# The last unit's candidate in two chunks of rows, its sums in PSUM, and statistics from PSUM

**Trace summary.** One profiled execution on the slowest core, in us unless ns is written; L12 is line 12 of the kernel. 1 busy time (PEld: TensorE's weight loads), 2 busy tenths in 40 slices (PEclk: granted clock), 3 DMA queues, 4 the chain that ended last, 5 costly groups with the idle time before them and its releaser, 6 DMA issues.

```text
span 940.9 us, 11675 instructions
## 1 busy us (share of the span) xinstructions
PE 925.7 (98%) x4098; PEld 766.7 (81%) x4098; DVE 814.3 (87%) x1366; ACT 471.8 (50%) x794; POOL 30.9 (3%) x37
## 2 busy tenths in 40 slices
PE   9999999999999999999999999999999999999994
PEld 7888888888888888888888888888888888888883
DVE  6888899888998889978898888988889888898877
ACT  5544555455544554455445554555445544554443
POOL 2000000000000000000000000000000000000005
PEclk9999999999999999999999999999999999999997
DMA  6321232223222321233113412242123321231111
GB/s 203 89 68 45 54 81 89 68 68 80 52 89 67 97 59 45 89 86 92 45 45 99 121 48 45 46 132 89 45 45 83 117 67 45 65 92 45 45 36 54
DMA packets 67360, 68.90 MB, mean 73 GB/s; under 512 B 5264, under 2 KB 62608, under 8 KB 67344
## 3 DMA queue, kind: packets, MB, share of 16 engines
q1 hardware_dynamic: 67184, 68.70, 26.6%
q0 software_dynamic: 160, 0.01, 0.0%
HBM read 19.40 MB, written 8.39 MB: 30 GB/s over the span
## 4 chain that ended last, share of the span: by engine, by line
PE 97%; POOL 1%; DMA 1%; issue 1%; DVE 1%; ACT 0%; POOLq 0%; SPq 0%; DVEq 0%
PE bank L415 32%; PE bank L413 32%; PE bank L414 32%; DMA adj_in<-in_adj_dram 1%; PE bank L449 0%; POOL hT L404 0%; POOL x_mixed L401 0%; DVE rh_lo L855 0%; POOL rstd L389 0%; POOLq L101 0%; DVE y L827 0%; DVE bank L847 0%; ACT r_sb L595 0%; ACT z_sb L607 0%; DVE rh L851 0%
## 5 line engine op out<-in xcount | busy, mean ns | idle before, releaser
L547 ACT CAST aT_hi<-bank 128x512 fp32r<-128x512 f32 x96 | 56.5, 589 | 198.7 <-PE bank L415 198.7
L413 PE MATMUL bank<-adjT_hi,nat_hi 128*128 128x512 f32 x384 | 149.5, 389 | 0.0
L415 PE MATMUL bank<-adjT_hi,nat_lo 128*128 128x512 f32 x384 | 149.4, 389 | 0.0
L414 PE MATMUL bank<-adjT_lo,nat_hi 128*128 128x512 f32 x384 | 149.4, 389 | 0.0
L847 DVE TENSOR_TENSOR bank<-bank,u_sb 128x512 f32<-128x512 f32 x96 | 66.7, 699 | 80.8 <-PE bank L415 78.5
L575 ACT ACTIVATE v_sb<-bank,bias 128x512 f32<-128x512 f32 x96 | 66.2, 690 | 80.0 <-PE bank L415 80.0
L728 DVE STREAM_TRANSPOSE h_blocks<-hT 128x512 f32<-128x512 f32 x94 | 101.7, 1082 | 0.0
L595 ACT ACTIVATE r_sb<-bank,bias 128x512 f32<-128x512 f32 x96 | 65.7, 689 | 56.0 <-DVE bank L847 56.0
L582 ACT COPY u_sb<-bank 128x512 f32<-128x512 f32 x96 | 56.3, 588 | 71.9 <-PE bank L415 71.9
L413 PEld LDWEIGHTS bank<-adjT_hi,nat_hi 128*128 128x128 f32 x384 | 72.1, 188 | 15.0
L414 PEld LDWEIGHTS bank<-adjT_lo,nat_hi 128*128 128x128 f32 x384 | 72.1, 188 | 15.0
(11 more groups left out here) (99 smaller groups left out, 1920.2 us busy)
## 6 DMA issues: line engine op xcount, KB each, us to landing
nat<-h_blocks SPq DMA_DIRECT2D x188, 128.0 KB, 2.7
x_in<-in_x_dram SPq DMA_DIRECT2D x16, 512.0 KB, 4.1
x_res<-x_in SPq DMA_DIRECT2D x16, 512.0 KB, 3.8
x_mixed<-in_x_dram SPq DMA_DIRECT2D x15, 512.0 KB, 3.8
hT<-x_blocks SPq DMA_DIRECT2D x60, 128.0 KB, 2.8
out_dram<-y SPq DMA_DIRECT2D x15, 512.0 KB, 4.6
adj_in<-in_adj_dram SPq DMA_DIRECT2D x2, 512.0 KB, 5.1
change<-in_L_gnn_u_w_dram SPq DMA_DIRECT2D x2, 256.0 KB, 7.8
```

Source lines behind the costliest of these rows:

```text
L413: nc.tensor.matmul(bank[:, :], w_hi, m_hi, start=first, stop=False)
L414: nc.tensor.matmul(bank[:, :], w_hi, m_lo, start=False, stop=False)
L415: return nc.tensor.matmul(bank[:, :], w_lo, m_hi, start=False, stop=last)
L547: nc.scalar.copy(aT_hi[:, j, :], ra_bank[j][:, :]).then_inc(a_hi_ready, 1)
```

**Starting point.**

| what | us |
|---|---|
| three timed runs | 943.43, 946.05, 1040.26 |
| their median | 946.05 |
| the profiled execution's own time | 942.71 |
| its span in the profile | 940.9 |
| PE busy | 925.7 (98%) |
| DVE busy | 814.3 (87%) |
| ACT busy | 471.8 (50%) |
| POOL busy | 30.9 (3%) |

**Task.**

```python
h = x
for _ in range(T):
    a_in = jnp.einsum('nm,bmd->bnd', in_mat, h)
    a_out = jnp.einsum('nm,bmd->bnd', out_mat, h)
    av = jnp.concatenate([a_in, a_out], axis=-1)
    z = jax.nn.sigmoid(_lin(av, w3_w, w3_b) + _lin(h, u3_w, u3_b))
    r = jax.nn.sigmoid(_lin(av, w4_w, w4_b) + _lin(h, u3_w, u3_b))
    hv = jnp.tanh(_lin(av, w5_w, w5_b) + _lin(r * h, u5_w, u5_b))
    h = (1.0 - z) * h + z * hv
...
x = _layernorm(x + h)
```

**Patch.** The last unit's candidate is formed in two chunks of 256 columns (rows of the item), each in PSUM banks of its own, with its own tanh and gating. For the last pair x comes transposed into the former x_mixed tiles, and VectorE adds h to it ahead; the gated change is then added to h + x. Chunk 0's sum is transposed by TensorE; for chunk 1 TensorE multiplies h + x and the change with the identity into the same PSUM tile. bn_stats reads these PSUM tiles. Scaling reads PSUM too: ScalarE scales the first two tiles and issues their store, VectorE the other two. Slot 0's statistics and scaling read the tile that the DMA brought, in which x is already contained. GpSimd keeps only the power of the variance.

```diff
-        old_product = x_mixed[1][:, :, :].rearrange("p (d t) i -> p d (t i)", d=DT)
+        xT = [x_mixed[i][:, :, :].rearrange("p (d t) i -> p d (t i)", d=DT) for i in range(SLOTS)]
...
+        CHUNKS = 2
+        WIDE = N // CHUNKS
+        CHUNK_TILES = NT // CHUNKS
+        chunk_bank = [v_bank, ra_bank]
+        tile_bank = u_bank + z_bank
...
+        def last_row(s, t):
+
+            h_row = nat[s][:, :].rearrange("p (a t x) -> p t a x", a=QUADS, t=NT)[:, t]
+            parts = nat[s][:, :].rearrange("p (a t d i) -> p t d a i", a=QUADS, t=NT, d=DT)[:, t]
+            return h_row, parts, y[s][:, t, :].rearrange("p (d a i) -> p d a i", d=DT, a=QUADS)
+
+        def last_tile(t):
+
+            return tile_bank[t][:, 0:D]
...
+            def move_last_x(p, s):
+
+                sp.wait_ge(x_blocks_ready, part(p, 1, 1))
+                for q in range(QUADS):
+                    sp.dma_start(xT[s][:, :, q * P:(q + 1) * P],
+                                 x_blocks[s][q * QUAD:(q + 1) * QUAD, :].rearrange("i (a d n) -> i a d n",
+                                                                                  a=QUADS, d=DT)
+                                 ).then_inc(xT_moved[s], 16)
...
+                    if k < SLOTS and last:
+                        move_last_x(p, k)
+                    if k == 0 and not last:
...
-            for i in range(HALVES):
-                tiles = slice(i * NT // HALVES, (i + 1) * NT // HALVES)
-                sp.wait_ge(last_y_ready, i + 1)
-                sp.dma_start(out_rows[B - 1][:, tiles, :], y[1][:, tiles, :]).then_inc(y_stored[1], 16)
+            sp.wait_ge(last_y_ready, 1)
+            sp.dma_start(out_rows[B - 1][:, CHUNK_TILES:NT, :], y[1][:, CHUNK_TILES:NT, :]).then_inc(y_stored[1], 16)
...
-            p = PAIRS - 1
-            residual(p, 0)
-
-            for j in range(HALVES):
-                pool.wait_ge(z_ready, half(p, UNITS - 1, j))
-                nc.gpsimd.tensor_tensor(old_product[:, j, :], z_sb[:, j, :], hT[1][:, j, :],
-                                        ALU.mult).then_inc(old_product_ready, 1)
-                pool.wait_ge(old_product_ready, j + 1)
-                nc.gpsimd.tensor_tensor(hT[1][:, j, :], hT[1][:, j, :], old_product[:, j, :],
-                                        ALU.subtract).then_inc(old_part_ready, 1)
             for s in range(SLOTS):
-                inverse_deviation(p, s)
+                inverse_deviation(PAIRS - 1, s)
...
+            def weigh_chunk(c, w, j, m_hi, m_lo, first, last):
+
+                columns = slice(c * WIDE, (c + 1) * WIDE)
+                out = chunk_bank[c][j][:, 0:WIDE]
+                for d in range(DT):
+                    cols = slice(j * P, (j + 1) * P)
+                    done = product(out, wT_hi[w][:, d, cols], wT_lo[w][:, d, cols], m_hi[:, d, columns],
+                                   m_lo[:, d, columns], first and d == 0, last and d == DT - 1)
+                return done
+
+            def last_candidate(p):
+
+                k = UNITS - 1
+                pe.wait_ge(v_ready, half(p, k - 1, 1))
+                for c in range(CHUNKS):
+                    if c == 1:
+                        pe.wait_ge(r_ready, half(p, k, 1))
+                    for j in range(HALVES):
+                        weigh_chunk(c, "w5", j, aT_hi, aT_lo, True, False)
+                    if c == 0:
+                        pe.wait_ge(rh_lo_ready, half(p, k, 1))
+                    for j in range(HALVES):
+                        weigh_chunk(c, "u5", j, rh_hi, rh_lo, False, True).then_inc(last_v_done, 1)
+
+            def last_rows(p):
+
+                pe.wait_ge(u_copied, half(p, UNITS - 1, 1))
+                for j in range(HALVES):
+                    pe.wait_ge(last_h_ready, j + 1)
+                    for t in range(CHUNK_TILES):
+                        done = nc.tensor.transpose(last_tile(t)[:, j * P:(j + 1) * P],
+                                                   hT[1][:, j, t * P:(t + 1) * P], ident[:, :])
+                        if j == 1:
+                            done.then_inc(last_transposed, 1)
+                pe.wait_ge(xh_ready[1], HALVES)
+                pe.wait_ge(z_ready, half(p, UNITS - 1, 1))
+                for j in range(HALVES):
+                    for t in range(CHUNK_TILES, NT):
+                        nc.tensor.matmul(last_tile(t)[:, j * P:(j + 1) * P], xT[1][:, j, t * P:(t + 1) * P],
+                                         ident[:, :], start=j == 0, stop=False)
+                for j in range(HALVES):
+                    pe.wait_ge(last_gated, HALVES + j + 1)
+                    for t in range(CHUNK_TILES, NT):
+                        done = nc.tensor.matmul(last_tile(t)[:, j * P:(j + 1) * P],
+                                                change[:, j, t * P:(t + 1) * P], ident[:, :],
+                                                start=False, stop=j == 1)
+                        if j == 1:
+                            done.then_inc(last_transposed, 1)
...
+                    if last and k == UNITS - 1:
+                        last_candidate(p)
+                        continue
                     if k > 0:
                         pe.wait_ge(v_ready, half(p, k - 1, 1))
                     for j in range(HALVES):
@@ -504,17 +564,10 @@
                     pe.wait_ge(rh_lo_ready, half(p, k, 1))
                     for j in range(HALVES):
                         weigh(v_bank[j], "u5", j, rh_hi, rh_lo, first=False).then_inc(v_done, 1)
-                    if k < UNITS - 1 or not last:
-                        for j in range(HALVES):
-                            adjacency(p, k + 1, j)
+                    for j in range(HALVES):
+                        adjacency(p, k + 1, j)
                 if last:
-
-                    for j in range(HALVES):
-                        pe.wait_ge(h_ready, half(p, UNITS - 1, j))
-                        for t in range(NT):
-                            done = nc.tensor.transpose(u_bank[j][:, t * P:(t + 1) * P],
-                                                       hT[1][:, j, t * P:(t + 1) * P], ident[:, :])
-                        done.then_inc(last_transposed, 1)
+                    last_rows(p)
...
+                def last_candidate(p):
+
+                    for c in range(CHUNKS):
+                        columns = slice(c * WIDE, (c + 1) * WIDE)
+                        for j in range(HALVES):
+                            act.wait_ge(last_v_done, HALVES * c + j + 1)
+                            nc.scalar.activation(v_sb[:, j, columns], chunk_bank[c][j][:, 0:WIDE], ACT.Tanh,
+                                                 bias=bias[:, 2, j:j + 1]).then_inc(last_v_ready, 1)
...
-            act.wait_ge(minus_mean_ready, 1)
+            p = PAIRS - 1
+            act.wait_ge(y_stored[0], stored(p))
+            act.wait_ge(nat_moved[0], moved(p, LAST_STEP))
+            act.wait_ge(shift_ready[0], 1)
             for t in range(NT):
-                nc.scalar.activation(y[0][:, t, :], y[0][:, t, :], ACT.Identity,
-                                     bias=minus_mean[:, t:t + 1]).then_inc(last_y_centred, 1)
-            act.wait_ge(rstd_ready, once(PAIRS - 1, 0))
-            for t in range(NT):
-                act.wait_ge(last_y_centred, t + 1)
-                done = nc.scalar.mul(y[0][:, t, :], y[0][:, t, :], rstd[0][:, t:t + 1])
+                _, parts, y_row = last_row(0, t)
+                done = nc.scalar.activation(y_row, parts, ACT.Identity, scale=rstd[0][:, t:t + 1],
+                                            bias=shift[0][:, t:t + 1])
             done.then_inc(last_y0_ready, 1)
+
+            act.wait_ge(y_stored[1], stored(p))
+            act.wait_ge(last_transposed, CHUNK_TILES)
+            act.wait_ge(shift_ready[1], 1)
+            for t in range(CHUNK_TILES):
+                done = nc.scalar.activation(y[1][:, t, :], last_tile(t), ACT.Identity, scale=rstd[1][:, t:t + 1],
+                                            bias=shift[1][:, t:t + 1])
+            done.then_inc(last_y1_scaled, 1)
+            act.wait_ge(last_y1_scaled, 1)
+            act.dma_start(out_rows[B - 1][:, 0:CHUNK_TILES, :], y[1][:, 0:CHUNK_TILES, :]).then_inc(y_stored[1], 16)
...
-                        nc.vector.tensor_tensor(hT[s][:, j, :], hT[s][:, j, :], change[:, j, :],
+                        old = hT[s]
+                        if last and k == LAST_STEP:
+                            dve.wait_ge(xh_ready[s], j + 1)
+                            old = xT[s]
+                        nc.vector.tensor_tensor(hT[s][:, j, :], old[:, j, :], change[:, j, :],
                                                 ALU.add).then_inc(h_ready, 1)
...
+                    if last and k == LAST_STEP:
+                        blocks(0)
+                        blocks(1)
+                        a_low(p, k + 1, 0)
+                        a_low(p, k + 1, 1)
+                        return
...
```

(170 more changed lines are left out.)

**Effect.** The kernel needs nearly the same time, 0.49% less.

The changed kernel takes 938.26 us (median of 6 runs, 938.03 to 938.71), the kernel before 943.39 us (median of 6). The ratio is 0.9951, with a 95% interval of 0.9941 to 0.9961: 0.5% faster, and clear of the noise. Against these six runs alone the medians give 0.9946; against the 942.89 us of 25 later runs of the kernel before they give 0.9951. One run of the kernel before took 1040.26 us; it was a disturbed one, and the ratio leaves it out. The profiled execution of after has a span of 936.7 us.

The account below looks back on a forecast made before the run. TensorE bounds the kernel up to the last product, then VectorE sets the tail. Terms from the last gating on gave 936.3 us, 4.6 us less; minus 0.6 us for narrow products, 4 us saved. Likeliest 939.5 us, range 936 to 944.

Parts of the forecast that it names:

- terms of the old h: Tail of the kernel before: GpSimd's work on the old h sits on the serial chain; after the change it is gone.
- ten half-width operations: VectorE's gating in the changed tail: ten operations at some 0.4 us each, estimated from 0.69 us for 512 columns.
- the end of the last gating: Point in the changed tail where VectorE finishes gating, put at about 928.8 us.
- Statistics and variance: Step on the tail's chain between the closing products and the power, put at about 2.0 us.
- the shift: Small step in the tail between the power and scaling, put at 0.2 us.
- the pace of the loads: TensorE: 256-column products no faster than 0.19 us loads; 48 take 9.1 for 5.4 us; 0.6 us counted at the end.
- the way to 947 us: Strongest contrary case: products at load pace, lower clock doubling the closing ones, no gain from two queued VectorE chunks; about 947 us.
- a lower clock for the closing matmuls: Part of the contrary case, on TensorE at the tail's end: a lower clock doubles the closing products.
- chunks that gain nothing: Part of the contrary case: the two chunks queued on VectorE bring no gain; no size of its own given.
- the first 256 rows be gated under the products: Last unit: VectorE gates the first 256 rows while TensorE still works; no separate size given.
- Scaling and store: End of the tail: 0.9 us for half the scaling on each of two engines, then the same 2.8 us for the store.
- closing products: TensorE's last products, between the last gating and the statistics, put at 0.6 us on the tail's chain.

**Why the prediction was right, and which of its steps were not.**

**The measured cause.** The tail, counted from VectorE's first addition to the r product of the last unit to the end of the span, is 4.39 us shorter (24.69 to 20.30 us), and two parts of the change make all of it. GpSimd no longer reads SBUF beside VectorE: with its work alone moved to VectorE in the kernel before, the tail fell by 1.72 us and the time from 942.89 to 941.05 us. And x is added ahead of the chain in both slots: with x added late again in both, the changed kernel's profiled tail was 3.35 us longer and it took 942.20 instead of 938.26 us. The other parts together (chunks, sum with the change in PSUM, shift, two store queues) gain nothing: by these tails they cost 0.68 us (1.72 - 0.68 + 3.35 = 4.39), by the median spans of all executions 0.2 us (1.9 - 0.2 + 2.9 = 4.6). The profiled execution with x late in both was the second longest of ten, and in it TensorE's granted clock fell to 0.50 by the closing matmuls, for which VectorE waited 0.92 us. In slot 1 the addition made ahead takes VectorE 1.28 us at 913.54, and VectorE still idles 1.57 us before its next work there. The split depends on the order of the steps. GpSimd work that reads SBUF, put beside the changed kernel, cost 5.69 us of tail: 4.3 us of longer VectorE instructions and a new wait of 1.30 us for TensorE at the lower clock.

**GpSimd.** The prediction had GpSimd hold up the chain with its terms of the old h, and counted them as gone. The trace of before shows no such wait: the first h - z*h was done at 926.08 us and VectorE added to it at 927.96, the second at 928.98 and 931.44. What GpSimd did cost, the prediction didn't name: beside it, four VectorE entries of the kernel before took 3.8 us longer than without it (2.38 for 1.47 us, 1.09 for 0.17, 1.76 and 1.57 for 0.68 each). With fills in GpSimd's place, the changed kernel took 938.64 us and VectorE's two-input instructions kept their lengths, so of GpSimd's reads and writes it is the reads that fit. The Trainium skill, "SBUF — State Buffer", section "Who interferes with whom", says that "a DVE instruction with two SBUF inputs contends with a GpSimd instruction that reads SBUF", not with one that only writes it. By that rule 938.3 us was to be expected with fills, and the trace agrees (gating at 0.42 us each; 1.49 and 1.30 us beside the reads).

**VectorE sets the tail.** The prediction put ten half-width operations at 0.4 us and the end of the last gating at 928.8. They took 0.42 us and the gating ended at 929.03, in a profile that reached the last unit 0.19 us later. Statistics and variance took 2.1 us for the 2.0 said, the power 1.01, the shift 0.16.

**Pace of the narrower matmuls.** The prediction feared that 256-column products would go at the pace of the loads (0.19 us each), and counted 0.6 us for it. They started every 0.12 us: 48 took 5.75 us (920.28 to 926.03) where 24 of 512 columns had taken 5.45. A load still shows 0.19 us, so successive loads overlap, and a load's duration is not its price. Nothing of the 0.3 us reached the end, as VectorE came to the last tanh 1.4 us late; with 24 products of 512 columns in their place the kernel took 938.17 us, as long as with the 48. Of the way to 947 us that the prediction named (the pace of the loads, a lower clock for the closing matmuls, chunks that gain nothing) only the last came true: the closing matmuls ran at a granted clock of 1.00. The Trainium skill, "TensorE: Matmul & The Clock Gate", section "Back-to-back issue gap", has N/2.4 + 2.5 ns for an isolated matmul at the full clock, from which 109 ns for 256 columns is an estimate; the trace has 120 in a stream of them, and the trace decides.

**Chunks.** The prediction let the first 256 rows be gated under the products, as part of the gain. With one chunk of 512 the kernel took 938.17 us, the same as with two (938.26). That term is worth zero.

**Scaling and store.** The prediction gave 0.9 us to half the scaling on each of two engines and 2.8 us to the store. Scaling took 1.02 us on ScalarE from PSUM (0.51 us a tile, where VectorE from SBUF had needed 0.35), and from its end to the end of the span it is 3.25 us (933.45 to 936.7) where it was 2.76. Splitting the last tiles over two engines and two queues won nothing: 5.59 us from the power on, for 5.19 before. With x added late in slot 1 the same split read SBUF, and it took 5.24 us.

**The sum.** A span 4.0 us shorter was forecast (936.9 us) and 4.2 us measured (936.7), but the terms are not all right. The closing products were counted at 0.6 us and the slower pace of narrow products at another 0.6 us; neither is on the path. Scaling with store was counted at 3.7 us and took 4.3, and the end of gating, statistics and variance came some 0.3 us later than said. That the sum still comes within 0.2 us is in part luck. The prediction's own 4.0 us, taken from the 942.71 us of the profiled run, give 938.7 us; it named 939.5 us as likeliest without a reason for the 0.8 us between, and that was 1.2 us above the measured 938.26.

**What to carry to other kernels.**

At the tail, list the work of the engine whose queue has no gaps: an operation taken out of it counts with its full length, and chunks that only cut it up give nothing. Where GpSimd relieves VectorE, compare VectorE's two-input instructions beside it with their twins elsewhere; where they are longer, taking the slice back can be faster even though VectorE then does more. A sum that doesn't depend on the last result (here h + x) belongs ahead of the chain, in an idle stretch of the same engine.

**What the runs showed of the hardware that was not expected.**

- A GpSimd slice of 9.4 us that reads SBUF cost the changed kernel 6.1 us though nothing used its results; with fills of 5.7 us it took 0.4 us more, and the tail was the same (20.29 and 20.30 us).
- Beside GpSimd's additions VectorE's instructions with two inputs in SBUF stretched (0.42 to 1.49 us), while those with one input in PSUM (1.28 us for two) and bn_stats (1.39 us for four) kept their lengths.
- VectorE's small one-input instruction var_eps (0.17 us) grew too: to 1.09 us beside GpSimd's tensor_tensor, and to 0.38 us beside a fill.
- A short stall of VectorE can cost a second time through TensorE's clock. With GpSimd reading beside, after 2.84 us of idling the granted clock read 0.50 and eight small matmuls took 1.91 us; in the changed kernel, with a longest idle of 0.88 us ahead of them, it stayed at 1.00 and they took 1.34 us. With x added late in both slots the idles were 1.07 and 0.82 us, and there too it read 0.50 and they took 1.91 us.
- The profiles differ by up to 1.4 us ahead of the last unit (916.18 to 917.61; the waits for the loads of adj read 0.2 to 1.8 us), so tails were compared from an anchor inside that unit.
